# Reordering an attention tile, a layer seam and a block boundary in an eight-core network kernel

## The diff under test

Four places are touched. In the attention tile, TensorE does `pv` of the old tile and the key projection ahead of the first transposes, the value projection between them, and the third scores ahead of the old tile's transposes and output projection; VectorE and ScalarE are reordered to match. In layer 1, WQKV lies behind the hole for W1 instead of ahead of it, so it covers W1 groups 2 and 3 of layer 0 in place of 4 and 5, and its load waits for step 15 of the last block in place of the last step. GpSimd issues the first three YT loads of layer 1 right behind that, and does the rotary table `rt` ahead of WOF and the zeroing of QZ. In the RWKV stage, ScalarE does `ht_s` and `h_s` behind the scaling copies `sc_s` at the three block boundaries.

```diff
--- before.py
+++ after.py
@@ -238,8 +238,11 @@
                 pa = ExitStack()
                 asb = lambda nm, shp, dty: pa.enter_context(
                     nc.sbuf_tensor(nm + f"_l{l}", shp, dty))
+                if l:
+                    asb("W1HOLE", [128, 32768], BF16)
                 self.WQKV = asb("WQKV", [128, CH, 1536], BF16)
-                asb("W1HOLE", [128, 32768], BF16)
+                if l == 0:
+                    asb("W1HOLE", [128, 32768], BF16)
                 self.WOF = asb("WOF", [128, 4, D], BF16)
                 self.KR = asb("KR", [128, 4, RING, 128], BF16)
                 self.VR = asb("VR", [128, RING, 512], BF16)
@@ -304,7 +307,7 @@
                 bsb = lambda nm, shp, dty: pb.enter_context(
                     nc.sbuf_tensor(nm + f"_l{l}", shp, dty))
                 self.W1G = [None] * 6
-                for g in (4, 5, 0, 1, 2, 3):
+                for g in (0, 1, 2, 3, 4, 5) if l else (4, 5, 0, 1, 2, 3):
                     self.W1G[g] = bsb(f"W1G{g}", [128, CH, 1024 if g < 5 else 512], BF16)
                 self.W2P = bsb("W2P", [128, NJ, 1024], BF16)
                 self.HACT = bsb("HACT", [128, NJ, FT], BF16)
@@ -670,25 +673,26 @@
                 if ahead:
                     qkv_pe(pe, l, n + 2, 0)
                 score_pe(pe, l, n, 1)
-                ptr_pe(pe, l, n, 0, 0)
                 if n:
                     pv_pe(pe, l, n - 1, 3)
-                ptr_pe(pe, l, n, 0, 1)
                 if ahead:
                     qkv_pe(pe, l, n + 2, 1)
+                ptr_pe(pe, l, n, 0, 0)
+                if ahead:
                     qkv_pe(pe, l, n + 2, 2)
+                ptr_pe(pe, l, n, 0, 1)
+                score_pe(pe, l, n, 2)
                 if n:
                     ot_pe(pe, l, n - 1)
                 pv_pe(pe, l, n, 0)
+                if n + 1 < NT:
+                    qkt_pe(pe, l, n + 1)
+                if n:
+                    wo_pe(pe, l, n - 1, 0)
                 ptr_pe(pe, l, n, 1, 0)
                 if n:
-                    wo_pe(pe, l, n - 1, 0)
-                if n + 1 < NT:
-                    qkt_pe(pe, l, n + 1)
-                score_pe(pe, l, n, 2)
+                    wo_pe(pe, l, n - 1, 1)
                 ptr_pe(pe, l, n, 1, 1)
-                if n:
-                    wo_pe(pe, l, n - 1, 1)
                 score_pe(pe, l, n, 3)
                 ptr_pe(pe, l, n, 2, 0)
                 pv_pe(pe, l, n, 1)
@@ -1125,17 +1129,16 @@
                     hqh_v(v, l, n + 3, 0)
                 if n:
                     on_v(v, l, n - 1)
-                pt_v(v, l, n, 0)
                 if ahead:
                     rope_v(v, l, n + 2, 1)
                 else:
                     zs_v(v, l, 0, n + 2 - NT)
-                if n:
-                    ya_v(v, l, n - 1, 0)
+                pt_v(v, l, n, 0)
                 max_v(v, l, n, 2)
                 if n + 3 < NT:
                     hqh_v(v, l, n + 3, 1)
                 if n:
+                    ya_v(v, l, n - 1, 0)
                     ya_v(v, l, n - 1, 1)
                 pt_v(v, l, n, 1)
                 max_v(v, l, n, 3)
@@ -1379,10 +1382,11 @@
                     e_s(s, ps)
                 if last:
                     sc_s(s, 0, ps // 4 + 1)
-                if ps + 5 < NT:
-                    ht_s(s, ps + 5)
-                if ps + 6 < NT:
-                    h_s(s, ps + 6)
+                else:
+                    if ps + 5 < NT:
+                        ht_s(s, ps + 5)
+                    if ps + 6 < NT:
+                        h_s(s, ps + 6)
                 if 0 <= g < NT and not last:
                     y0_s(s, g)
                 if ps < NPS:
@@ -1494,19 +1502,18 @@
                 ex_s(s, l, n, 0, 1)
                 if ahead:
                     sq_s(s, l, n + 2, 0)
+                    sq_s(s, l, n + 2, 1)
                 pt_s(s, l, n, 0)
+                ex_s(s, l, n, 1, 0)
+                ex_s(s, l, n, 1, 1)
                 if ahead:
-                    sq_s(s, l, n + 2, 1)
-                ex_s(s, l, n, 1, 0)
+                    vr_s2(s, l, n + 2)
                 if n:
                     of_s(s, l, n - 1)
-                if ahead:
-                    vr_s2(s, l, n + 2)
-                ex_s(s, l, n, 1, 1)
-                pt_s(s, l, n, 1)
                 if n + 1 < NT:
                     qz_s(s, l, n + 1)
                     kr_s(s, l, n + 1)
+                pt_s(s, l, n, 1)
                 ex_s(s, l, n, 2, 0)
                 ex_s(s, l, n, 2, 1)
                 if not ahead:
@@ -1696,7 +1703,7 @@
 
         def qz_g(g, l):
             R = A[l]
-            g.wait_ge(pool_done.sem, pool_done.at("yb2", 0, NT - 1) if l
+            g.wait_ge(pool_done.sem, pool_done.at("rt", 1, 0) if l
                       else pool_done.at("ai", NPS - 1))
             for h in range(2):
                 g.memset(R.QZ[64 - 64 * h:128 - 64 * h, h, :, :, :], 0.0
@@ -1775,13 +1782,12 @@
         def attn_g(g, l):
             R = A[l]
             if l:
-                for n in range(4):
-                    yt_g(g, l, n)
+                yt_g(g, 1, 3)
+                rt_g(g, 1, 0)
                 g.wait_ge(pe_done.sem, pe_done.at("w2", 0, NF - 1, 3, 1))
                 wof_g(g, 1)
                 g.wait_ge(pool_done.sem, pool_done.at("yb2", 0, NT - 1))
                 qz_g(g, 1)
-                rt_g(g, 1, 0)
             for n in range(2):
                 qkb_g(g, l, n)
                 qkn_g(g, l, n)
@@ -1839,8 +1845,11 @@
             yb2_g(g, l, 1)
             for n in range(4 * NF):
                 if l == 0 and n == 4 * NF - 4:
+                    g.wait_ge(pe_done.sem, pe_done.at("w1a", 0, NF - 1, 15))
+                    wa_g(g, 1)
                     g.wait_ge(pe_done.sem, pe_done.at("w1a", 0, NF - 1, NJ - 1))
-                    wa_g(g, 1)
+                    for t in range(3):
+                        yt_g(g, 1, t)
                 if l == 1 and n:
                     fo_g(g, n - 1)
                 if n + 2 < 4 * NF:
```

## What the kernel has to compute

```python
x = x + layernorm(rwkv(layernorm(x)))           # k, v, r projections, a scan over tokens, W_o
y = layernorm(x)
for l in range(2):
    h = shift_token(y)                          # second half of the features from the token before
    q, k, v = split(h @ wqkv[l], 3)
    q, k = rotary_xpos(l2norm(q) * q_scale[l], l2norm(k) * k_scale[l])
    y = y + local_attention(q, k, v) @ wo[l]    # softmax over the own and the previous 512 keys
    h = layernorm(shift_token(y)) * ln_g[l] + ln_b[l]
    a, g = split(h @ w1[l] + b1[l], 2)
    y = y + (a * gelu(g)) @ w2[l] + b2[l]
x = x + layernorm(y)
```

## Where the time went without the edit

| what | value |
|---|---|
| time, median of 3 runs | 2169.27 us (2168.08 to 2169.42) |
| time of the profiled execution | 2158.27 us |
| its span, slowest core (core 2) | 2156.7 us |
| busy share PE, DVE, ACT, POOL | 80%, 51%, 43%, 19% |
| 475 to 823 us (attention 0): busy PE, DVE, ACT | 243.95, 221.60, 200.33 of 348.00 us |
| 823 to 1230 us (feed-forward 0, most of it): busy PE | 404.95 of 407.00 us |
| 1230 to 1300 and 1300 to 1340 us (seam): busy PE | 55.31 of 70.00 and 23.54 of 40.00 us |
| 1340 to 1690 us (attention 1): busy PE, DVE, ACT | 246.43, 219.97, 199.39 of 350.00 us |

### Its profile

The page is one execution under the profiler, slowest core; times in us unless marked ns, Lnnn a source line. Parts: engine busy times, 40 slices in busy tenths (PEclk is TensorE's granted clock), DMA queues, the critical chain, the costliest instruction groups (busy, mean ns, idle before and its releaser), DMA issues.

```text
span 2156.7 us, 32690 instructions; the slowest of 8 cores (2142.1 to 2156.7 us)
## 1 busy us (share of the span) xinstructions
PE 1716.6 (80%) x10292; PEld 873.8 (41%) x10488; DVE 1104.6 (51%) x1632; ACT 932.5 (43%) x1743; POOL 406.3 (19%) x428
## 2 busy tenths in 40 slices
PE   4664757657777758999999976777775999999997
PEld 2221323224444444444444433444444444444443
DVE  6989888745666663322222213566666333342423
ACT  6677786545656652221222202566655122122210
POOL 2111111233322201010101014332220102030302
PEclk9877888879999988999999988999998999999999
DMA  9401211763344466320203074434436723030301
GB/s 187 81 20 35 80 48 64 144 178 83 93 99 94 89 138 136 80 69 22 96 1 108 1 139 79 84 93 95 103 79 137 148 58 108 30 105 4 103 25 59
DMA packets 81787, 182.93 MB, mean 85 GB/s; under 512 B 6098, under 2 KB 27090, under 8 KB 81620
## 3 DMA queue, kind: packets, MB, share of 16 engines
q0 software_dynamic: 38080, 59.87, 19.1%
q1 hardware_dynamic: 43540, 120.96, 17.1%
HBM read 194.53 MB, written 46.15 MB: 112 GB/s over the span
## 4 chain that ended last, share of the span: by engine, by line
PE 62%; DVE 15%; ACT 9%; issue 8%; DMA 3%; POOL 1%; DVEq 1%; ACTq 0%; SPq 0%; POOLq 0%
PE ba_l L752 14%; PE bg_l L752 14%; PE by_l L782 14%; PE psa_l L516 8%; DVE MX_l L1071 3%; PE psa_l L590 2%; PE psa_l L568 2%; ACT PTB_l L1471 2%; DVE SS_l L1057 2%; PE psa_l L523 2%; PE psa_l L647 2%; PE po L433 1%; PE pr L418 1%; DMA YL_l<-yb 1%; DVE AA L949 1%
## 5 line engine op out<-in xcount | busy, mean ns | idle before, releaser
L1207 DVE SCALAR_TENSOR_TENSOR HACT_l<-ba_l,SMW,GE_l 128x512 bf16<-128x512 f32 x176 | 132.2, 751 | 441.1 <-PE ba_l L752 423.0
L752 PE MATMUL ba_l<-HB_l,W1G_l 128*128 128x512 bf16 x1382 | 330.3, 379 | 1.4
L752 PE MATMUL bg_l<-HB_l,W1G_l 128*128 128x512 bf16 x1378 | 329.8, 379 | 1.6
L1557 ACT ACTIVATE GE_l<-bg_l,SMW 128x512 bf16<-128x512 f32 x176 | 120.9, 687 | 449.5 <-PE bg_l L752 416.2
L782 PE MATMUL by_l<-W2P_l,HACT_l 128*128 128x512 bf16 x1376 | 305.6, 379 | 1.7
L1459 ACT ACTIVATE PRB_l<-psa_l,MX_l 128x640 bf16<-128x640 f32 (+4 forms) x256 | 184.4, 724 | 74.8 <-DVE MX_l L1071 67.7
L1071 DVE TENSOR_REDUCE MX_l<-psa_l 128x2 f32<-128x1280 f32 (+4 forms) x128 | 169.3, 1323 | 77.4 <-PE psa_l L573 53.6
L752 PEld LDWEIGHTS bg_l<-HB_l,W1G_l 128*128 128x128 bf16 x1408 | 137.8, 98 | 166.8 <-issue 1.8
L752 PEld LDWEIGHTS ba_l<-HB_l,W1G_l 128*128 128x128 bf16 x1408 | 137.8, 98 | 166.1
L782 PEld LDWEIGHTS by_l<-W2P_l,HACT_l 128*128 128x128 bf16 x1408 | 137.2, 98 | 163.3
L590 PE MATMUL psa_l<-CBF,PRB_l 128*128 128x128 bf16 x1120 | 109.8, 227 | 115.1 <-ACT PTB_l L1471 86.9
(11 more groups left out here) (157 smaller groups left out, 2421.7 us busy)
## 6 DMA issues: line engine op xcount, KB each, us to landing
W1G_l<-w1i POOLq DMA_DIRECT2D x10, 2048.0 KB, 17.3
YR_l<-ya SPq DMA_DIRECT2D x32, 512.0 KB, 3.7
yb<-YR_l SPq DMA_DIRECT2D x32, 512.0 KB, 3.4
YL_l<-yb SPq DMA_DIRECT2D x64, 256.0 KB, 5.6
YS_l<-yb SPq DMA_DIRECT2D x32, 512.0 KB, 3.5
W2P_l<-w2p POOLq DMA_DIRECT2D x10, 1024.0 KB, 32.5
YT_l<-ya POOLq DMA_DIRECT2D x64, 128.0 KB, 3.7
ya<-YS_l SPq DMA_DIRECT2D x16, 512.0 KB, 2.9
```

What stands on the lines that cost most here:

```text
L752: i = pe.matmul(bank[:], R.W1G[j // 4][:, kc, s_ % 8 * 128: s_ % 8 * 128 + 128], R.HB[:, kc, :], start=(kc == 0), stop=(kc == CH - 1))
L1207: v.scalar_tensor_tensor(R.HACT[:, j, :], R.BA[jp][:], smw(f"b1i{l}")[:, 2 * j:2 * j + 1], R.GE[:, jp, :], ALU.add, ALU.mult).then_inc(dve ...
L1557: s.activation(R.GE[:, jp, :], R.BG[jp][:], AF.Gelu, bias=smw(f"b1i{l}")[:, 2 * j + 1:2 * j + 2]).then_inc(act_done.sem, act_done.tick("ge ...
```

## Expected

No engine was taken as full: chains of short waits set the attention pace, and TensorE stands still at the seam. 2169 less 22 us (seam) and 22 us (attention tiles) gave 2125 us, range 2104 to 2148 us.

## Measured

The edit saved 2.2% of the run time.

The time went from 2168.91 us (median; 2168.08 to 2169.42) to 2120.62 us (2115.8 to 2123.5). The ratio is 0.9775, with a 95% interval of 0.9757 to 0.9794. That is 48.3 us less. In some executions the cores of one die run at a lower granted clock and the time is some per cent longer; they enter no time and no ratio of this document.

A forecast was written before the change was run, and what follows sets the result against it.

The forecast's parts named there:

- Seam, predicted 22 us: Seam before layer 1: first projections about 15 us earlier and the rotation some 7 us sooner, together 22 us.
- 10.5 us wait for YT: Seam: TensorE waits 10.51 us for YT because GpSimd issues the loads late; issued right after the weights they are in time.
- the 7 us for the rotary table: Seam, after the last W2 products: VectorE waits for the rotary table; done earlier, the rotation starts some 7 us sooner.
- YT was to give 15 us: Seam: with the inputs loaded early, layer 1's first projections start about 15 us earlier, 1278 in place of 1293.
- third scores 2.7 us earlier: Attention tile: third scores start at about 579 in place of 581.78, some 2.7 us earlier.
- Fourth scores 1.4 us later after the third: Attention tile: work moved between third and fourth scores makes that stretch about 5.2 us in place of 3.84.
- Net 1.4 us a tile at best, 0.8 us counted: Attention tiles: 1.4 us each at best, 39 us for 28 tiles; counted 0.8 us each, 22 us in all.
- Waits that turn up elsewhere: Attention tiles: new waits should eat about half of the 39 us gain, place not named.
- First stage, counted as zero: Block boundaries of the first stage, where ScalarE's copies move: priced at zero.
- The way to a slower kernel: Attention tiles: ScalarE's Q and K copies and key squares delay needed copies, adding 1.5 us a tile; about 2189 us; slower 0.04.

## Looking back

### Why the prediction was right

**Main cause.** TensorE waits less in two places, and each earns its gain by itself. In an attention tile, which has four scores with a row maximum for each, the third scores start 6.4 us after the second ones in place of 9.1 us. At the seam TensorE no longer stands 10.5 us for YT, the input tiles of layer 1 that GpSimd loads. In stage lengths that is about 24 us from the two attention stages (350.5 to 336.6 us and 348.0 to 337.6 us) and 21 us from the seam between feed-forward 0 and attention 1 (505.6 to 484.8 us with the feed-forward stage). With the attention reorder alone the stages took 336.4 and 335.2 us and the seam stayed; with the seam change alone its stretch took 484.1 us and the attention stages stayed at about 350 us. The moved ScalarE copies of the first stage add a few us at most: alone they gave a ratio of 0.9977 (0.9954 to 1.0). The traces show 45 us in these stages, and 2 us of shorter boundaries in the first; the timed 48.3 us agree with that only if the first stage was equally slow in the timed runs of both kernels, which is argued below and not shown.

**Seam, predicted 22 us: right in size, 20.9 us from the first W2 product of the last block to the first scores (medians, 81.1 to 60.2).** The prediction was that TensorE's 10.5 us wait for YT and the 7 us for the rotary table were both on the path, and that the loads would be there in time if issued right after the weights. The first two hold: the table was to give 7 us and gave 6.1 (from the last W2 product to the first scores 21.1 us before, 15.0 after, on every core), and YT was to give 15 us and gave the other 14.8, once the weights WQKV were loaded earlier too. For the third it named only the late issue. With YT issued early but WQKV left in its old place, so that both loads go out together at the end of the W1 steps, YT still landed 28 us after its issue and TensorE waited for it, 7.7 us in three pieces, and then ran the projections partly at half clock (6.8 us in place of 5.3, at a mean granted clock of 0.81). Only 12.2 of the 20.9 us were won. The earlier load of WQKV, which the prediction passed over, is worth the other 8.7 us. The Trainium skill, "DMA: Bandwidth & Descriptors", section "Two DMAs through the same engine are not ordered", says that within one queue of one DMA engine descriptors start in order; the trace agrees, as 128 KB loads issued by GpSimd right behind its 3072 KB load took 28 us, their packets starting only as the last of the large load's did, and 3.5 us with that load issued 21 us earlier. SyncE's loads for the rotary table ran beside them in the first case and not in the second, and their share of the delay was not separated.

**Attention tile, third scores 2.7 us earlier: right in size.** The interval from the second to the third row maximum fell from 8.43 to 5.78 us on core 2, and the third scores start 6.4 us after the second ones in place of 9.1.

**Fourth scores 1.4 us later after the third: right.** That interval grew from 3.89 to 5.54 us, 1.65 us, as the output projection and the two additions moved into it.

**Net 1.4 us a tile at best, 0.8 us counted: the middle tiles did better.** They became shorter by 1.7 us each on core 2 (22.3 to 20.6 us) and by 1.5 us as a mean over the eight cores. About 1.1 us of it is the net of the two intervals above. The rest, 0.7 us on core 2 and 0.5 in the mean, is in the interval from the first to the second row maximum (6.37 to 5.67 us on core 2), which the prediction did not touch. It goes with TensorE's granted clock. Before, some tiles had a query projection at half clock. Two of them on core 2, at the same place of two tiles that follow one another:

```profile
570.58 1.67 PE L516 MATMUL psa_l<-WQKV_l,HQ_l 128*128 128x512 bf16 x7
...
592.45 3.19 PE L516 MATMUL psa_l<-WQKV_l,HQ_l 128*128 128x512 bf16 x7 [0.22 <-issue]
```

Between 592 and 598 us the granted clock was 0.72, against 1.00 between 570 and 576 us. Core 3 of the kernel before had a mean of 1.00 through its middle nine tiles, and there the interval was 5.65 us and a tile 21.7 us in the old order too. Over 560 to 760 us the mean granted clock was 0.96 to 0.98 on seven of the eight cores before, and is 1.00 on six of them after; on core 2 it is 0.97 too with either part of the reorder alone, and 1.00 with both. Why the clock falls less often in the new order is not shown: TensorE was busy 3.43 of the 6 us before the clock fell at 592.1, and as long at the same place of the tile before (564.5 to 570.5) and in the kernel after (593.8 to 599.8), where it stayed up.

**"Waits that turn up elsewhere": right that there are some, and they sit at the stage's end.** The last two tiles have no projection, and there the same reorder puts the layer norm statistics of the feed-forward ahead of VectorE's copy of the first transposes. Core 2 of the kernel after, last tile but one, L1163 the statistics, L1087 the copy:

```profile
769.66 1.49 DVE L1163 BATCH_NORM_STATS2 BS_l<-YL_l 128x6 f32<-128x512 f32 x2
...
773.33 0.49 DVE L1087 COPY PTB_l<-psa_l 128x640 bf16<-128x640 bf16 x1
...
773.97 0.58 PE L526 MATMUL psa_l<-CBF,OTK_l 128*128 128x128 bf16 x4 [1.71 <-DVE PTB_l L1087]
```

The statistics begin at 769.66 and the copy only at 773.33, and TensorE's transposes of the old tile's output wait for the copy. The step from the last but one to the last tile takes 23.8 us, against 20.6 us before and 19.8 us with the third scores moved alone, where the copy stays ahead. In the mean over the cores this step and what follows it in the stage are 4 us longer than before, in each layer. So each stage gave 10 to 14 us and the two together 24, where 22 were counted: the per-tile gain was undersized and the give-back at the end not seen, and the two nearly cancel. That the sum came so close is in part luck.

**The prediction did not see that neither half of the tile's change works alone.** It reasoned as if the early third scores were the mechanism. With them alone the time did not change (ratio 0.9989, 0.9978 to 1.0): 1.90 us won in one interval, 1.64 us lost in the next. With the key and value projections moved alone it got worse (ratio 1.0164, 1.0118 to 1.021), 17 us a stage. In the middle tiles, 7 of the 17 us, the timeline shows VectorE's copy, now behind the rotation, hold up the old tile's transposes, and these ScalarE's exponential and the third scores; another 8 us are in the last three steps, where the copy stands behind the statistics. Together the first of these losses vanishes. The timelines show why: the third scores no longer stand behind the old tile's results, and the key projection, started 1.1 us after the second scores in place of 2.5 us, brings the squares and with them the exponentials forward (the squares start 3.1 us after the second scores, and 4.5 us with the third scores moved alone).

**First stage, counted as zero: nearly right.** The stage's length in the profiles (472.5 before, 481.0 after) looks like a loss of 9 us, but three kernels with this stage untouched had 483.5 to 484.5 us on one chip, where the moved copies alone had 481.8, and two had 472.4 and 473.1 on another. The long form thus comes without the moved copies. Attention (24.3), seam (20.8) and the some 2 us of the shorter boundaries add up to 47 us.

**The way to a slower kernel** that was named, ScalarE's copies of Q and K and the key squares standing ahead of copies that TensorE needs, did not come about; its like did, on VectorE, in the kernel with the projections moved alone.

### What to carry to other kernels

When engines run fixed orders and wait for each other, price a reorder by intervals of the chain that repeats (here from one row maximum to the next), and write down where the moved work lands: what one interval gains another may lose. Test the halves of such a change apart, but do not drop a half because it is worthless or harmful alone (here 0.9989 and 1.0164 of the time alone, and 24 us less together). A small load is not early because it is issued early: look at what its queue carries ahead of it, and move the big transfer first. And look at the tiles at the end of a loop, where the work that the order was tuned around is missing.

### What the runs showed of the hardware

The same instructions of the first stage run in two forms, one short and one long, which differ from core to core within one execution. Busy time and clock of two cores of the kernel with the attention part alone, whose first stage is as before:

```profile
core 0: us, PE busy (x) PEld busy (x) DVE busy (x) ACT busy (x) POOL busy (x), PEclk, DMA share, GB/s
345.00:405.00 60.00, 47.02 (x199) 20.17 (x201) 50.29 (x65) 39.21 (x55) 11.33 (x29) 0.91 0.27 65
...
core 2: us, PE busy (x) PEld busy (x) DVE busy (x) ACT busy (x) POOL busy (x), PEclk, DMA share, GB/s
345.00:405.00 60.00, 48.79 (x175) 19.32 (x173) 47.21 (x61) 32.89 (x44) 7.86 (x25) 0.74 0.16 57
```

Core 0 takes about 21.5 us a pass with the clock at 0.91; core 2 does fewer matmuls (175 against 199) in as much busy time at 0.74, and on such cores a pass takes about 24.1 us. PEclk is a mean of the two levels, 1.2 and 2.4 GHz. The Trainium skill, "TensorE: Matmul & The Clock Gate", section "What's actually happening", has the clock follow how busy TensorE has lately been; that would fit a form that keeps itself up, as a slower TensorE makes the other engines wait, but neither this nor why a core enters it was tested. The eight cores of before all had the short form when profiled, 11 us below the kernel's own timed runs. That those had the long one is argued from the other kernels, not shown. A difference of about 10 us between profiles of this kernel says nothing until the first stage is compared by itself.
